# A graph network's node stage moved into its first edge sweep, its first gathers taken as raw rows, and its loops placed at instruction-block heads

## The chip, the core and the metric

The kernel runs on one core of a Trainium2 chip. The engines of that core are PE (matrix products and transposes), DVE and ACT (elementwise work and reductions), POOL (here little more than the issuer of the indirect DMAs that gather rows) and SP (issuer of plain DMAs). Each runs its own program; they meet through semaphores. The metric is the device time of one execution in microseconds (us).

## What is computed

12500 nodes with 128 features, 200000 edges sorted by target. Two layers, cut from the reference:

```python
h = jnp.maximum(_layernorm(x), 0.0)
# layer 0
neigh = segment_sum(h[src], dst, N_NODES)
rst = (1.0 + eps[0]) * h + neigh
x = x + relu(relu(rst @ W1 + b1) @ W2 + b2)
h = jnp.maximum(_layernorm(x), 0.0)
# layer 1: hn = _layernorm(h) * gamma + beta
t = gelu(concatenate([hn[src], edge_vector], 1) @ Wt + bt)
q = hn[dst] @ Wq + bq;  k = t @ Wk + bk
attn = sum(k * q) * edge_weight / sqrt(128)
a = exp(attn - segment_max(attn)[dst]);  a = a / (segment_sum(a)[dst] + 1e-16)
x = x + h + gelu(segment_sum(a * (t @ Wv + bv)))
```

The product `concatenate([hn[src], edge_vector]) @ Wt` is split: a row per node (`hn @ Wt[:128] + bt`, called A or source rows) is gathered per edge, and the edge half is a product of its own.

## The kernel before

**Tiling.** Edges are padded to 98 chunks of 2048 (16 columns of 128 edges, `COLS`; 8 blocks of 256, `BPC`). Nodes are padded to 98 tiles of 128 rows, in 14 groups of 7 (`GT`). A block's targets lie in a window of 40 nodes (`WIN`), whose start comes from the data. Everything is float32.

**Stages, one after the other.** (1) `constants`. (2) `node_norm`: the 14 groups are normalised, the rows h written to DRAM (`h_rows`), and (1+eps)·h, turned, is laid into the accumulator `acc` (features by nodes, on chip). (3) `edge_tables`: window starts from the targets. (4) `gin_sweeps`, the first sweep: per chunk SP loads the chunk's indices (L548) and 1 MB of turned edge features (L550); POOL waits in front of the chunk (`hold`, L500) and gathers 2048 rows of h by 16 indirect DMAs (L506); PE multiplies the edge features by their half of Wt (L572) and sums the gathered rows into windows with a one-hot matrix (L583); ACT copies the edge products (L602) and stores 1 MB of them for the second sweep (L610); DVE builds the one-hot (L467) and adds the 8 windows of sums to `acc` (L629). (5) `node_mid`: from `acc`, per group, the two products of layer 0, the residual, two normalisations, A, the query-key rows `qk` and their bias `ck`; it writes `residual_rows`, `source_rows`, `qk_cols`, `qk_bias_cols`. (6) `attention_sweeps`, the second sweep, which gathers source rows per edge (the same L500 and L506) and does layer 1 with a running maximum. (7) `node_end`.

**What sets the order.** Each engine runs a handwritten step per chunk, with peeled steps and a loop of four chunks (`over_chunks` L85, its loop L94; `over_stages` L102, its loop L110). Chunk n uses gather buffer n mod 4 and other buffers n mod 2. In `gin_sweeps` SP waits for the buffer's last gather before an index load and for `product` of the chunk before, in front of the edge load; POOL waits for its indices and for the sums of four chunks before. PE does the products of chunk n, then the sums of chunk n-1. Around the sweeps lies a loop over window passes (`Fori(0, span + 1, WIN)`), run once here; at its head all semaphores are cleared between barriers, and `next_windows` makes the window tables before any engine of the sweep starts.

Of the kernel before, what the change touches and what calls it, by code (L numbers as in the profile page):

```python
# [61 lines left out]
PEEL = 4  # L62
assert TILES % (2 * GT) == 0 and NBLK % PB == 0 and NCH % 4 == 2 and HALF <= 512

def wait(eng, sem, value):

    if isinstance(value, int) and value <= 0:
        return
    eng.wait_ge(sem, value)  # L70

class Chunk:
# [3 lines left out]
    def __init__(self, base, n):  # L77

        self.j, self.k = n % 2, n % 4
        self.c = n if base is None else 4 * base + n  # L80
        self.h = n // 2 if base is None else 2 * base + n // 2
        self.g = n // 4 if base is None else base + n // 4
        self.last = base is None and n == NCH - 1

        self.two_before = (n - 2) % 4, (n - 2) // 4 + 1 if base is None else base + (n - 2) // 4 + 1  # L85

def over_chunks(eng, step):
# [13 lines left out]
def over_stages(eng, step):  # L102

    def at(base, n):
        step(*(Chunk(base, n - k) if base is not None or 0 <= n - k < NCH else None for k in range(4)))

    for n in range(PEEL):
        at(None, n)
    with eng.Fori(0, (NCH - PEEL - 2) // 4) as i:  # L110
        for n in range(PEEL, PEEL + 4):
            at(i, n)
    for n in range(NCH - 2, NCH + 3):
# [8 lines left out]
def build_gnn(nc, a):  # L122

    with ExitStack() as ctx:
        def sb(name, shape, dt=F32):
# [22 lines left out]
            "span": sb("span", [1, 1], I32),  # L148
            "eps1": sb("eps1", [P, 1]),
            "spare": sb("spare", [1, 1]),  # L150
        }
        constants(nc, a, g)
        node_norm(nc, a, g, h0)
        edge_tables(nc, a, g, first)
        span = nc.values_load(g["span"][0:1, 0:1], min_val=0, max_val=N)
        gin_sweeps(nc, a, g, h0, ew, first, span)
        node_mid(nc, a, g, res, arow, qk, ck)
# [6 lines left out]
class Stage:  # L164
# [22 lines left out]
    def clear(self, gathers=False):  # L187

        self.nc.all_engine_barrier()  # L190
        if gathers:
            self.nc.gpsimd.dma_reset()
            self.nc.all_engine_barrier()
        for s in self.sems:
            self.nc.sync.sem_clear(s)
# [3 lines left out]
def constants(nc, a, g):  # L199

    with ExitStack() as ctx:
        st = Stage(nc, ctx, "constants")
        iota_i = st.sb("iota_i", [P, WIN], I32)
        zeroed, identity_ready, iota_ready = st.sem("zeroed"), st.sem("identity_ready"), st.sem("iota_ready")
        eps_in, ones_ready, float_ready = st.sem("eps_in"), st.sem("ones_ready"), st.sem("float_ready")
        with nc.Block() as block:

            @block.sync
            def _(sp):
                sp.dma_start(g["eps1"][:, :], a["eps"].to_broadcast([P, 1])).then_inc(eps_in, 16)  # L210

            @block.gpsimd
            def _(gp):
                gp.memset(g["ident"][:, :], 0.0).then_inc(zeroed, 1)
                gp.iota(iota_i[:, :], pattern=[[1, WIN]], base=0, channel_multiplier=0).then_inc(iota_ready, 1)
                gp.wait_ge(zeroed, 1)
                gp.affine_select(out=g["ident"][:, :], in_=g["ident"][:, :], compare_op=ALU.not_equal, fill=1.0,
                                 base=0, pattern=[[-1, P]], channel_multiplier=1).then_inc(identity_ready, 1)
                gp.wait_ge(identity_ready, 1)

            @block.vector
            def _(v):
                v.memset(g["ones"][:, :], 1.0).then_inc(ones_ready, 1)
                v.wait_ge(iota_ready, 1)
                v.tensor_copy(g["iota"][:, :], iota_i[:, :]).then_inc(float_ready, 1)
                v.wait_ge(eps_in, 16)
                v.tensor_scalar(g["eps1"][:, :], g["eps1"][:, :], 1.0, None, ALU.add).then_inc(float_ready, 1)
                v.wait_ge(float_ready, 2)
                v.wait_ge(ones_ready, 1)
        st.clear()  # L230

NORM_STEPS = ("stats", "held", "means", "var", "std", "rstd", "shift")

def norm_steps(st, name):
    return {**{k: st.sem(f"{name}_{k}") for k in NORM_STEPS}, "spare": st.sb(name + "_spare", [1, 1])}

def norm_moments(v, x, m, s, G):  # L240

    for t in range(GT):
        v.bn_stats(m["stats"][:, t, :], x[:, t, :]).then_inc(s["stats"], 1)
    wait(v, s["stats"], (G + 1) * GT)

    wait(v, s["held"], G)
    v.tensor_tensor(s["spare"][:, :], m["eps"][0:1, 0:1], m["eps"][0:1, 0:1], ALU.mult).then_inc(s["held"], 1)
    for t in range(GT):
        v.bn_aggr(m["mv"][:, t, :], m["stats"][:, t, :]).then_inc(s["means"], 1)  # L250
    wait(v, s["means"], (G + 1) * GT)
    v.tensor_scalar(m["var"][:, :], m["mv"][:, :, 1], LN_EPS, None, ALU.add).then_inc(s["var"], 1)

def norm_root(act, m, s, G):
    wait(act, s["var"], G + 1)
    wait(act, s["rstd"], G - 1)
    act.activation(m["std"][:, :], m["var"][:, :], ACT.Sqrt).then_inc(s["std"], 1)

def norm_scales(v, m, s, G):

    wait(v, s["std"], G + 1)
    v.reciprocal(m["rstd"][:, :], m["std"][:, :]).then_inc(s["rstd"], 1)
    wait(v, s["rstd"], G + 1)
    v.scalar_tensor_tensor(out=m["shift"][:, :], in0=m["mv"][:, :, 0], scalar=-1.0, in1=m["rstd"][:, :],
                           op0=ALU.mult, op1=ALU.mult).then_inc(s["shift"], 1)

def norm_buffers(st, g):  # L270
    return [{"stats": st.sb(f"stats{u}", [P, GT, 6]), "mv": st.sb(f"mv{u}", [P, GT, 2]), "eps": g["eps1"],
             **{k: st.sb(f"{k}{u}", [P, GT]) for k in ("var", "std", "rstd", "shift")}} for u in range(2)]

def node_norm(nc, a, g, h0):

    with ExitStack() as ctx:
        st = Stage(nc, ctx, "node_norm")
        x, h = st.two("x", [P, GT, D]), st.two("h", [P, GT, D])
        m = norm_buffers(st, g)  # L280
        hT = [st.ps(f"hT{u}", (P, 1024)) for u in range(2)]
        x_in, h_out = st.sem2("x_in"), st.sem2("h_out")
        s = norm_steps(st, "n")
        h_ready, hT_ready, acc_ready = st.sem("h_ready"), st.sem("hT_ready"), st.sem("acc_ready")
        x_rows = a["x"].rearrange("(g t p) d -> g p t d", t=GT, p=P)
        h_rows = h0.rearrange("(g t p) d -> g p t d", t=GT, p=P)
        st.clear()
        block = ctx.enter_context(nc.Block())

        def pairs(eng, step):  # L290

            for u in range(2):
                step(u, 0, u)
# [1087 lines left out]
```

## Time and profile before

| | us |
|---|---|
| runs (3) | 6301.05, 6318.57, 6340.52; median 6318.57 |
| profiled execution | 6306.47; its span 6304.0 |
| busy PE / POOL / DVE / ACT in it | 3285 / 3137 / 1858 / 1304 |
| granted TensorE clock, mean | 0.655 of full speed |

Times in the trace run from the start of the span. A stage is read by the lines of its instructions; where an engine stands idle, the trace names what its wait ended with: another engine's instruction, a DMA, "remote" (a semaphore whose giver it does not resolve), or "issue" (nothing that the profile shows).

### The profile page before, as it was taken

Reading aid. Unit: us, or ns where it says so; the run is one execution under the profiler, and the core shown is the slowest. Engines: PE = TensorE matmul, PEld = TensorE weight load, DVE = VectorE, ACT = ScalarE, POOL = GpSimd, SP = SyncE. Lnnn points to the kernel's source line nnn. Section 1 sums busy time; section 2 is a strip of 40 time slices with the busy share of each in tenths; the row PEclk is TensorE's granted clock in tenths of the full one; section 3 lists DMA queues with packets and bytes.
Section 4 is the critical chain, followed back from the end, with each engine's and each line's share of the span. In section 5 each row is a group of like instructions: output and inputs, shape, how many; then the busy total and the mean of one; then the engine's idle time right before and its main releaser. Section 6 shows DMA issues by size and latency. Waiting matters only on the chain. (4 is left out here: it accounts for less than half of the span.)

```text
span 6304.0 us, 72968 instructions
## 1 busy us (share of the span) xinstructions
PE 3285.1 (52%) x20056; PEld 2917.3 (46%) x20057; DVE 1858.1 (29%) x5996; ACT 1303.5 (21%) x2114; POOL 3136.5 (50%) x3343
## 2 busy tenths in 40 slices
PE   2343444434444444465455665656555566656564
PEld 2343444434444444432444554555455555545454
DVE  3000100100010000154344444444444444444443
ACT  3000001000000100153222222222222222222223
POOL 0666655656566566402454544555544455555540
PEclk9556556556555655687566766666666666676767
DMA  4343434434344434423222222222222222222223
GB/s 123 98 130 115 136 111 128 129 112 125 120 130 124 134 110 121 118 88 98 68 82 80 83 79 73 76 81 81 81 80 74 74 81 81 81 81 81 81 66 84
DMA packets 364892, 614.69 MB, mean 98 GB/s; under 512 B 109604, under 2 KB 237335, under 8 KB 339624
## 3 DMA queue, kind: packets, MB, share of 16 engines
q1 hardware_dynamic: 237284, 298.04, 16.8%
q0 software_dynamic: 100352, 205.72, 12.2%
q10 hardware_dynamic: 27076, 109.29, 4.2%
q14 instruction: 160, 1.31, 0.1%
q8 instruction: 20, 0.33, 0.0%
HBM read 477.54 MB, written 135.23 MB: 97 GB/s over the span
## 5 line engine op out<-in xcount | busy, mean ns | idle before, releaser
L506 POOL DMA_INDIRECT attention_t<-source_rows,attention_idx x1568 | 1568.8, 1000 | 487.4 <-issue 487.4
L506 POOL DMA_INDIRECT gin_hs<-h_rows,gin_idx x1568 | 1497.1, 955 | 493.0 <-issue 491.2
L572 PE MATMUL gin_ew_ps<-gin_wt_edge,gin_evT 128*128 128x128 f32 x3136 | 651.3, 373 | 1128.4 <-issue 810.4
L572 PEld LDWEIGHTS gin_ew_ps<-gin_wt_edge,gin_evT 128*128 128x128 f32 x3136 | 584.1, 276 | 1190.8 <-issue 857.7
L1003 PE MATMUL attention_sc_q<-attention_qw,attention_tT 128*128 x3136 | 610.8, 361 | 978.7 <-ACT attention_tT L1084 491.1
L1003 PEld LDWEIGHTS attention_sc_q<-attention_qw,attention_tT 128*128 128x128 f32 x3136 | 558.0, 268 | 1035.9 <-issue 1035.7
L500 POOL TENSOR_TENSOR spare<-ones 1x1 f32<-1x1 f32 x196 | 50.7, 259 | 1706.2 <-PE attention_sum_ps L1040 1013.0
L629 DVE TENSOR_TENSOR acc<-acc,gin_sums 128x40 f32 x784 | 154.5, 197 | 2278.8 <-PE gin_sums L583 1181.4
L602 ACT ACTIVATE gin_ews<-gin_ew_ps 128x512 f32<-128x512 f32 x392 | 231.1, 598 | 2316.6 <-remote 1663.0
L583 PE MATMUL gin_sums<-gin_hot,gin_hs 128*128 128x40 f32 x3136 | 521.5, 332 | 256.6 <-issue 252.2
L583 PEld LDWEIGHTS gin_sums<-gin_hot,gin_hs 128*128 128x128 f32 x3136 | 526.1, 256 | 242.7 <-issue 238.6
L1040 PE MATMUL attention_sum_ps<-attention_e_hot,attention_t 128*128 128x96 f32 x3136 | 608.0, 381 | 15.8 <-issue 15.6
L1040 PEld LDWEIGHTS attention_sum_ps<-attention_e_hot,attention_t 128*128 128x128 f32 x3136 | 588.8, 293 | 37.1 <-issue 36.7
L1084 ACT ACTIVATE attention_tT<-attention_tT_ps 128x512 f32<-128x512 f32 x392 | 231.9, 597 | 1439.0 <-remote 1156.9
L988 PE MATMUL attention_tT_ps<-ident,attention_t 128*128 128x128 f32 x1568 | 299.4, 323 | 236.1 <-ACT attention_t L1079 155.8
L1216 DVE TENSOR_TENSOR attention_below<-attention_masked,attention_row_bank 128x80 f32<-128x80 f32 x784 | 126.9, 233 | 947.3 <-PE attention_row_bank L1027 606.8
L1079 ACT ACTIVATE attention_t<-attention_t 128x512 f32<-128x512 f32 x392 | 243.4, 628 | 488.5 <-DVE attention_t L1123 467.5
L988 PEld LDWEIGHTS attention_tT_ps<-ident,attention_t 128*128 128x128 f32 x1568 | 215.2, 167 | 266.8 <-issue 221.2
L1200 DVE TENSOR_TENSOR attention_mnew<-attention_mnew,attention_row_bank 1x40 f32 x784 | 143.9, 184 | 613.0 <-issue 386.2
L1123 DVE TENSOR_TENSOR attention_t<-attention_t,attention_ews 128x512 f32<-128x512 f32 x392 | 245.4, 687 | 81.0 <-issue 58.7
L1140 DVE TENSOR_TENSOR attention_biased<-attention_sc_q,attention_cw 128x80 f32<-128x80 f32 x784 | 130.9, 234 | 131.6 <-issue 87.6
L922 POOL MEMSET rows<- 1x12928 f32 x1 | 10.9, 10863 | 297.8 <-POOLq L640 297.8
(137 smaller groups left out, 2974.2 us busy)
## 6 DMA issues: line engine op xcount, KB each, us to landing
gin_evT<-in_edge_attr_cols SPq DMA_DIRECT2D x98, 1024.0 KB
edge_products<-gin_ews ACTq DMA_DIRECT2D x98, 1024.0 KB
attention_ews<-edge_products SPq DMA_DIRECT2D x392, 256.0 KB
gin_hs<-h_rows,gin_idx POOLq DMA_INDIRECT x1568
attention_t<-source_rows,attention_idx POOLq DMA_INDIRECT x1568
attention_qw<-qk_cols SPq DMA_DIRECT2D x98, 160.0 KB
attention_cw<-qk_bias_cols SPq DMA_DIRECT2D x98, 132.0 KB
attention_fade<-fades SPq DMA_DIRECT2D x98, 132.0 KB
```

The lines of the kernel that those rows point to most:

```text
L506: gp.indirect_dma_start(out=out[:, k, :], out_offset=None, in_=rows[:, :], compute_op=op, in_offset=bass.IndirectOffsetOnAxis(ap=idx[:, k: ...
L572: mm = pe.matmul(ew_ps[q % 2][:, k * P:(k + 1) * P], evT[f.j][:, at:at + P], wt[:, :], start=True, stop=True)
L583: mm = pe.matmul(sums[j][:, b * WIN:(b + 1) * WIN], hs[bk.k][:, k, :], hot[j][:, k, :], start=(k % SUB == 0), stop=(k % SUB == SUB - 1))
L602: act.activation(ews[f.j][:, 4 * q:4 * q + 4, :].rearrange("p k d -> p (k d)"), ew_ps[q % 2][:, :], ACT.Copy).then_inc(ew_sb, 1)
L629: v.tensor_tensor(g["acc"][:, bass.ds(at, WIN)], g["acc"][:, bass.ds(at, WIN)], sums[bk.j][:, b * WIN:(b + 1) * WIN], ALU.add).then_inc(ad ...
L988: mm = pe.transpose(tT_ps[q % 2][:, k * P:(k + 1) * P], t[f.k][:, 4 * q + k, :], g["ident"][:, :])
L1003: mm = pe.matmul(sc_ps[:, o:o + WIDE], tT[q % 2][:, (n % 4) * P:(n % 4 + 1) * P], qw[j][:, bass.ds(off, WIDE)], start=True, stop=True)
L1040: mm = pe.matmul(sum_ps[:, bass.ds(off, WIDE)], t[bk.k][:, k, :], e_hot[j][:, k, :], start=False, stop=True, skip_group_check=True)
L1079: act.activation(x, x, ACT.Gelu).then_inc(s["t_sb"], 1)
L1084: act.activation(tT[q % 2][:, :], tT_ps[q % 2][:, :], ACT.Copy).then_inc(s["tT_sb"], 1)
L1123: v.tensor_tensor(x, x, ews[q][:, :, :], ALU.add).then_inc(s["summed"], 1)
L1200: v.tensor_tensor(some, some, row_bank[0:1, b * WIN:(b + 1) * WIN], ALU.max).then_inc(s["raised"], 1)
```

## The change

**The node stage moves into the first sweep.** `constants`, `node_norm`, `edge_tables` and `node_mid` go. `head` builds the tables and loads the node weights (12 small loads beside the edge weight). Then every step of the sweep also works on one window of 256 rows (`MW`, two tiles) whose start, `spot`, is computed from the targets and read into a register by SP and PE; the 98 windows overlap, and a later one writes the rows of an earlier one again. The window passes through six stages in as many steps (f, bk, p1, p2, r4, a5): load x and normalise, add (1+eps)·h by a product of its own, W1 and W2, residual, normalise twice, A, query, key, and the stores. Five more steps drain the pipeline behind the last chunk.

**Normalised rows for the gathers** are made in steps 0 and 1 (`NODE_PARTS = (6, 8)` groups). The first four chunks (`RAW`) gather rows of x itself, chunk 0 already in `head`, and DVE and ACT normalise them in place (`edge_rows`). POOL's gather of chunk 4 waits for all groups. Behind the sweep POOL gathers chunk 0's raw rows once more, for a further pass.

**Loops.** `engine_loop` puts a loop's body at the head of an instruction block and hints the jump back. SP loads indices one chunk earlier (`ahead=1`). `next_windows` runs inside the sweeps' blocks, and POOL's first gather of the second sweep uses indices loaded at the very start. The second sweep and `node_end` are otherwise as before.

The core of the diff, parts of `gin_sweeps` and the loops:

```diff
+def engine_loop(eng, start, end):
+    return eng.bass.Fori(start, end, engines=[eng.engine], hint_back_edge=True, head_slot={eng.engine: 0})
...
-def over_stages(eng, step):
+def over_stages(eng, step, deep=4, peel=PEEL, ahead=0):
...
-    with eng.Fori(0, (NCH - PEEL - 2) // 4) as i:
+    with engine_loop(eng, 0, (NCH - peel - 2) // 4) as i:
...
+                    def step(a1, f, p0, p1, p2, r4, a5):
+                        if a1 and (a1.at is None or a1.at > 4):
+                            wait(sp, gathered[a1.k], landed(Chunk(a1.base, a1.n - 4)))
+                            sp.dma_start(idx[a1.k][:, :], src[bass.ds(a1.c, 1)].rearrange("a p k -> p (a k)")).then_inc(idx_in[a1.k], 16)
...
+                        if p0:
+                            m = p0
+                            at = spot(sp, x_reg, g, m.c)
+                            wait(sp, s["x1"], m.c - 1)
+                            sp.dma_start(x[m.j][:, :, :], rows_at(a["x"], at)).then_inc(x_in[m.j], 16)
...
+                            if f.at == RAW:
+                                for u in range(2):
+                                    gp.wait_ge(h_out[u], 16 * (GROUPS // 2))
...
+                            gather_chunk(gp, idx[f.k], a["x"] if f.at is not None and f.at < RAW else h0, hs[f.k], gathered[f.k])
+                    over_stages(gp, step, 6, MID_PEEL)
+
+                    gp.wait_ge(sums_ready, NCH - 1)
+                    gather_chunk(gp, g["idx0"], a["x"], hs0, raw0_again)
...
+                    def first_product(m):
+                        at = spot(pe, u_reg, g, m.c)
+                        wait(pe, added, (m.c + 1) * BPC)
+                        wait(pe, s["u_sb"], m.c)
+                        pe.matmul(u_ps, W["W1"][:, :], g["acc"][:, bass.ds(at, MW)], start=True, stop=False)
+                        wait(pe, s["zT"], m.c + 1)
+                        pe.matmul(u_ps, W["W1"][:, :], zT[:, :], start=False, stop=True).then_inc(s["u_ps"], 1)
...
+                    def step(f, bk, p1, p2, r4, a5):
+                        if p2:
+                            turn(p2)
+                        if p1:
+                            turn_own(p1)
+                            first_product(p1)
+                        if f:
+                            edge_product(f, 0)
+                        if p1:
+                            second_product(p1)
+                        if p2:
+                            by_source(p2)
+                        if f:
+                            edge_product(f, 1)
+                            edge_product(f, 2)
+                        if p2:
+                            by_target(p2)
+                        if f:
+                            edge_product(f, 3)
+                        if bk:
+                            add_rows(bk)
```

**PE in the loop of the first sweep, before.** The loop's head and its first chunk; L572 are edge products, L583 sums of gathered rows, L70 semaphore waits against registers.

```order
L94 UNCONDITIONAL_BRANCH
L94 ISA
L70 ISA
L572 MATMUL gin_ew_ps<-gin_wt_edge,gin_evT 128x128 x8
L70 REGISTER_ALU
L572 MATMUL gin_ew_ps<-gin_wt_edge,gin_evT 128x128 x4
```

**PE there in the changed kernel.** One step of the loop from its first product to its sums; L688 and L690 are the W1 products, L703 W2, L718 A, L722 query, L727 and L728 key and its bias, L667 edge products, L680 sums. Four transposes stand ahead (L711, L696).

```order
L688 MATMUL gin_uy_bank<-acc,gin_w_W 128x256
L690 MATMUL gin_uy_bank<-gin_n_zT,gin_w_W 128x256
L77 ISA
L667 MATMUL gin_ew_ps<-gin_w_edge,gin_evT 128x128 x4
L703 MATMUL gin_uy_bank<-gin_w_W,gin_n_u 128x128 x2
L718 MATMUL gin_ta_bank<-gin_w_Wt,gin_n_hT 128x128 x2
L722 MATMUL gin_qk_bank<-gin_n_hT,gin_w_Wq 128x256
L667 MATMUL gin_ew_ps<-gin_w_edge,gin_evT 128x128 x4
L77 REGISTER_ALU
L667 MATMUL gin_ew_ps<-gin_w_edge,gin_evT 128x128 x4
L727 MATMUL gin_qk_bank<-gin_n_q,gin_w_WkT 128x256
L728 MATMUL gin_c_bank<-gin_n_q,gin_c_bk 1x256
```

Between the four quarters of the edge products, which stood side by side, now stand the node products; the sums stay last.

**SP in the loop, before.** One chunk: the index load and the edge load, each behind a wait.

```order
L548 ISA
L548 DMA gin_idx<-in_src_chunks 128x16
L70 REGISTER_ALU
L550 ISA
L550 DMA gin_evT<-in_edge_attr_cols 128x2048
```

**SP there in the changed kernel.** One chunk up to the store of A; the stores of `qk_cols`, `qk_bias_cols` and `residual_rows` follow, each behind a wait (`spot` is loaded into a register three times a step, L426).

```order
L600 ISA
L600 DMA gin_idx<-in_src_chunks 128x16
L77 REGISTER_ALU
L603 ISA
L603 DMA gin_evT<-in_edge_attr_cols 128x2048
L426 REGISTER_ALU
L426 TENSOR_LOAD pos
L611 ISA
L611 DMA gin_x<-in_x 128x2x128
L426 TENSOR_LOAD pos
L620 ISA
L620 DMA source_rows<-gin_A 128x2x128
```

Behind the index and edge loads of a chunk now stand one load and four stores, and the next index load waits behind them.

## Rows read from the trace of the kernel before

**Rows 1.** Page: the span in 40 slices.

```profile
PE   2343444434444444465455665656555566656564
...
POOL 0666655656566566402454544555544455555540
PEclk9556556556555655687566766666666666676767
```

**Rows 2.** Busy time by stage: stretch, length, then PE, PEld, DVE, ACT, POOL (instructions), clock, DMA share.

```profile
6.00:104.00 98.00, 24.55 (x98) 18.98 (x98) 36.48 (x252) 56.23 (x127) 0.00 (x0) 1.00 0.45 131
...
140.00:2666.00 2526.00, 1139.65 (x6272) 1092.15 (x6272) 232.05 (x880) 231.07 (x392) 1515.28 (x1665) 0.59 0.41 122
2666.00:2940.00 274.00, 171.14 (x714) 96.98 (x714) 137.87 (x561) 146.42 (x294) 10.62 (x1) 0.81 0.32 96
2940.00:2965.00 25.00, 2.98 (x4) 1.16 (x4) 13.07 (x9) 1.28 (x1) 9.44 (x6) 0.50 0.07 19
2965.00:6200.00 3235.00, 1889.82 (x12606) 1657.00 (x12607) 1380.06 (x4138) 824.33 (x1196) 1600.01 (x1665) 0.68 0.28 78
```

**Rows 3.** Timeline of POOL: start, length, instruction, idle time before and its releaser.

```profile
159.73 0.18 POOL L500 TENSOR_TENSOR spare<-ones 1x1 f32<-1x1 f32 x1
...
179.80 0.18 POOL L500 TENSOR_TENSOR spare<-ones 1x1 f32<-1x1 f32 x1
...
229.49 0.18 POOL L500 TENSOR_TENSOR spare<-ones 1x1 f32<-1x1 f32 x1 [9.54 <-remote]
...
2611.57 0.18 POOL L500 TENSOR_TENSOR spare<-ones 1x1 f32<-1x1 f32 x1
...
2630.68 0.94 POOL L506 DMA_INDIRECT gin_hs<-h_rows,gin_idx  x1 [0.30 <-issue]
...
2963.87 0.18 POOL L500 TENSOR_TENSOR spare<-ones 1x1 f32<-1x1 f32 x1 [15.23 <-DMA attention_idx<-in_src_chunks]
2964.21 0.98 POOL L506 DMA_INDIRECT attention_t<-source_rows,attention_idx  x1 [0.15 <-issue]
```

**Rows 4.** Groups of instructions, 400 to 2600 us: count, busy, mean, idle before, releasers.

```profile
L506 POOL DMA_INDIRECT gin_hs<-h_rows,gin_idx x1370 | 1309.2, 956 | 431.7 <-issue 430.2 <-DMA gin_idx<-in_src_chunks 0.9 <-remote 0.6
L500 POOL TENSOR_TENSOR spare<-ones 1x1 f32<-1x1 f32 x86 | 16.3, 190 | 443.8 <-DMA gin_idx<-in_src_chunks 353.2 <-remote 89.9
```

**Rows 5.** Waits, 400 to 2600 us: total, times, longest.

```profile
ACT gin_ews L602 <- remote: 1447.0, 116, 43.8
DVE acc L629 <- PE gin_sums L583: 1071.3, 48, 52.8
POOL spare L500 <- DMA gin_idx<-in_src_chunks: 353.2, 26, 15.5
```

**Rows 6.** Busy time in 20 us slices of the sweep (columns as in rows 2).

```profile
940.00:960.00 20.00, 18.70 (x137) 18.40 (x138) 4.75 (x18) 5.75 (x10) 8.01 (x10) 0.84 0.73 234
960.00:980.00 20.00, 6.19 (x15) 4.22 (x15) 0.00 (x0) 0.12 (x1) 15.26 (x18) 0.50 0.50 158
980.00:1000.00 20.00, 5.61 (x24) 5.07 (x24) 2.40 (x9) 2.29 (x4) 11.17 (x13) 0.50 0.14 36
1000.00:1020.00 20.00, 8.50 (x52) 7.91 (x52) 2.38 (x9) 0.60 (x1) 15.26 (x18) 0.67 0.51 158
1020.00:1040.00 20.00, 5.89 (x28) 6.02 (x28) 0.00 (x0) 0.60 (x1) 12.08 (x13) 0.50 0.17 46
```

**Rows 7.** Timeline of DVE: the sweep's last sums.

```profile
2660.14 2.49 DVE L629 TENSOR_TENSOR acc<-acc,gin_sums 128x40 f32 x8 [3.10 <-PE gin_sums L583]
```

**Rows 8.** Timeline of DVE across one loop end of the attention sweep.

```profile
3766.44 0.49 DVE L1161 TENSOR_TENSOR attention_xm<-attention_masked 128x320 f32<-128x320 f32 x1
3769.51 2.54 DVE L1123 TENSOR_TENSOR attention_t<-attention_t,attention_ews 128x512 f32<-128x512 f32 x4 [2.58 <-issue]
```

**Rows 9.** Waits, 2965 to 6170 us, and DVE's group behind the loop end.

```profile
POOL spare L500 <- PE attention_sum_ps L1040: 1013.0, 89, 16.0
...
L1123 DVE TENSOR_TENSOR attention_t<-attention_t,attention_ews 128x512 f32<-128x512 f32 x392 | 245.4, 687 | 81.0 <-issue 58.7 <-DMA attention_t<-source_rows,attention_idx 22.3
```

More of the change, by code:

```diff
@@ L185, in sem2, with renew, done @@
         return [self.sem(f"{name}_{j}") for j in range(2)]
-    def clear(self, gathers=False):
-        self.nc.all_engine_barrier()
[L191 to L195, printed above, removed]
-        self.nc.all_engine_barrier()
-def constants(nc, a, g):
+    def renew(self):
+        self.nc.gpsimd.dma_reset()
+        self.done()
+    def done(self):
+        numbers = sorted(s.num for s in self.sems)
+        at = 0
+        while at < len(numbers):
+            end = at
+            while end + 1 < len(numbers) and numbers[end + 1] == numbers[end] + 1:
+                end += 1
+            self.nc.sync.sem_clear(range(numbers[at], numbers[end] + 1))
+            at = end + 1
+        self.nc.all_engine_barrier()
@@ L230, in constants @@
[L230 to L252, printed above, removed]
@@ L363, in edge_tables @@
[L363 to L367 removed]
+        idx_in, acc_ready = st.sem("idx_in"), st.sem("acc_ready")
         by_block = st.sb("by_block", [PB, KB, BLOCK], I32)
@@ new lines, in next_windows @@
+    v.tensor_scalar(g["start"][:, :], g["start"][:, :], float(WIN), None, ALU.add).then_inc(w["tables"], 1)
+    v.wait_ge(w["spread"], 2)
+    for k in range(2):
+        v.tensor_tensor(g["rel"][:, k * half:(k + 1) * half, :], g["dst"][:, k * half:(k + 1) * half, :],
+                        bank[k][:, 0:half].unsqueeze(2).to_broadcast([P, half, SUB]),
+                        ALU.subtract).then_inc(w["tables"], 1)
+    v.wait_ge(w["tables"], 6)
+    v.tensor_copy(g["spot"][:, :], g["spots"][1][:, :]).then_inc(w["tables"], 1)
@@ L463, in onehot_op, with spread_starts, spot @@
+    v.wait_ge(w["tables"], 7)
+def spread_starts(pe, g, w, capped, bank):
+    half = NBLK // 2
+    pe.wait_ge(w["capped"], 1)
+    for k in range(2):
+        pe.matmul(bank[k][:, 0:half], g["ones"][0:1, :], capped[:, k * half:(k + 1) * half],
+                  start=True, stop=True).then_inc(w["spread"], 1)
+    pe.wait_ge(w["tables"], 7)
+def spot(eng, reg, g, c):
+    eng.load([reg], g["pos"][0:1, bass.ds(c, 1)])
+    return eng.snap(reg, min_val=0, max_val=NP - MW)
 def onehot_op(v, g, out, c, op=ALU.is_equal):
@@ L537, in gin_sweeps @@
+        one = lambda rows, G: rows[G:G + 1].rearrange("a p t d -> p (a t) d")
+        groups = [range(sum(NODE_PARTS[:n]), sum(NODE_PARTS[:n + 1])) for n in range(len(NODE_PARTS))]
+        assert sum(NODE_PARTS) == GROUPS
+        landed = lambda m: 16 * COLS * (m.g + (1 if m.k else 0))
+        rows_at = lambda rows, at: rows[bass.ds(at, MW), :].rearrange("(t p) d -> p t d", p=P)
         with nc.Fori(0, span + 1, WIN):
-            st.clear(gathers=True)
-            next_windows(nc, g, st, w, hs[0][:, :, :].rearrange("p k d -> p (k d)"))
@@ new lines, in add_sums @@
+                    def add_sums(bk):
+                        load_bases(v, dve_regs, g, bk.c)
+                        for b in range(BPC):
+                            at = window(v, dve_regs[b])
+                            if b == 0:
+                                wait(v, sums_ready, bk.c + 1)
+                            if b == 0:
+                                wait(v, s["u_ps"], bk.c - 1)
+                            wait(v, added, bk.c * BPC + b)
+                            v.tensor_tensor(g["acc"][:, bass.ds(at, WIN)], g["acc"][:, bass.ds(at, WIN)],
+                                            sums[bk.j][:, b * WIN:(b + 1) * WIN], ALU.add).then_inc(added, 1)
```

917 lines of the change are left out of this document (485 added, 432 removed).

## Prediction

> **What bounds the kernel now.** I read the page's slices first, then busy time by stage, then POOL's timeline, and last the waits inside the first sweep. The slices show two long stretches, and no engine is full in either: PE stands at 4 to 6 tenths, POOL at 4 to 6, and the granted clock is mostly in the middle [rows 1]. By stage, the first sweep is 2526 us, the node stage behind it 274 us, the setup of the second sweep 25 us, the second sweep 3235 us [rows 2]. In the first sweep PE is busy 1140 of 2526 us and POOL 1515, so neither is the bound by its sum alone.
>
> POOL's timeline gives the pace. Two chunks whose gathers wait for nothing start at 159.73 and 179.80, so 20.1 us is what POOL needs for one chunk (16 indirect DMAs at 0.956 us with 0.31 us of issue between). Chunk 4 starts at 229.49 and chunk 97 at 2611.57: 2382 us for 93 chunks, 25.6 us each [rows 3]. The 5.5 us that are left agree with what POOL waits in front of a chunk: 443.8 us in 86 chunks, 5.2 each [rows 4].
>
> What fills those 5.5 us is seen in slices. In 100 us PE runs 137, 15, 24, 52 and 28 matmul records: 256, just the four chunks' 64 each. One slice of 20 us carries 54% of them, at 18.7 us busy; in the other four POOL issues for 11 to 15 us of 20, and PE, ACT and DVE crawl [rows 6]. ACT stands up to 43.8 us and DVE up to 52.8 us behind work that needs far less [rows 5]. So the sweep alternates: POOL gathers some two chunks, the others hardly move, then POOL waits for an index load (353.2 us in 26 waits [rows 5]) while they catch up at full rate. The transfers are not the limit: the DMA share falls to 0.14 and 0.17 in slow slices [rows 6] and is 0.41 in the mean [rows 2]. Why the others crawl the trace does not say; I use only that they do. From this the rule I forecast by: a chunk costs POOL's 20.1 us plus what the others still need when POOL stands, so work added to PE, ACT and DVE inside the sweep is not free although each is under half busy.
>
> **The change, part by part.** The sum is made against the profiled execution, 6306 us; it is 12 us under the median of the runs, 6319.
>
> *Node stage removed from behind the sweep.* The last gather of the first sweep ends at 2631.6 and the second sweep's first gather starts at 2964.2: 332.6 us [rows 3]. After the change there remain the last chunk's sums, which end at 2662.6, 31 us behind that gather [rows 7]; five drain steps of the node pipeline; and the second sweep's tables. A drain step is a chain of some eight handoffs through PE, ACT and DVE for two tiles. Before, a tile cost 274/98 = 2.8 us with everything in flight [rows 2], so two tiles cost 5.6 us at least; I take 6 us a step, 30 us. Tables and first issue I take at the old setup's 25 us [rows 2]: the large memsets leave POOL, but the tables still go first. POOL's new second gather of chunk 0's raw rows (16 issues, 20 us) lies beside the drain. So 31 + 30 + 25 = 86 us remain: **-245 us**, with bounds -270 (the steps at half) and -200.
>
> *Start.* Chunk 4's gather starts at 229.5 [rows 3]. It now needs all 14 groups of normalised rows, which took 98 us by themselves, ACT being busy 56 and DVE 36 [rows 2]. They run in steps 0 and 1 beside the gathers of chunks 1 to 3, and ACT and DVE also normalise 4 chunks of 16 landed columns, by the old stage's 56/98 and 36/98 us a tile some 9 and 6 us a chunk. The edge tables, in the 36 us between 104 and 140 [rows 2], now go first, so groups begin near 35 us. If they keep their pace, chunk 4 starts near 135 (-95); if the crawl beside POOL's gathers holds them as long as it did the other engines, near 230 (0). I take 185: **-45 us**.
>
> *Node work per step.* Each of the 98 steps works on a window of 256 rows, two tiles, so the 98 tiles are computed about twice. In the old stage a tile cost PE 171.1/98 = 1.75, DVE 1.4 and ACT 1.5 us [rows 2]; two tiles make 3.5, 2.8 and 3.0 us, and the node's own rows, normalised again, add two transposes on PE. By records it is alike: 22 more matmul records at the fast slice's 137 in 20 us are 3.2 us [rows 6]. If all of it fell where POOL stands, the chunk would cost 3.7 us more; if all of it fell beside the gathers, nothing. Against it stands the index load, which SP now issues one chunk earlier: of the 353.2 us in 26 waits for it, 4.1 us per chunk, some goes [rows 5]. What waits next is the sums of four chunks before, for POOL's four buffers; that is PE's work and mostly late too, so I credit a third of it less rounding, 1.2 us. Net +2.5 us for 94 chunks: **+235 us**. Bounds: 0, and the second sweep's pace of 3235/98 = 33.0 us [rows 2], +7.4 us or +690: there PE, with 19 us busy per chunk, is what POOL waits for (1013 us in 89 waits [rows 9]). The changed sweep, by 1140/98 + 3.5 to 4 = 15 to 16 us of PE, lies between the two sweeps and nearer the second in PE, nearer the first in DVE (2.4 + 3 to 5, against 14).
>
> *What the added waits hold up.* PE's first product waits for the sums of the step before to be added on DVE (8 adds, 2.5 us [rows 7]); behind it on PE stand this chunk's edge products and sums. PE covers a part of it with four transposes, so less than 2.5 us of a step is exposed; that lies inside the bounds. SP's stores wait for ACT and DVE, and behind them stand the next index and edge loads; with the crawl a late store delays a gather. Each step adds 5 transfers of about 0.5 MB together to some 3 MB; at a DMA share of 0.41 [rows 2] I cost them at nothing, and had they no cover, at a sixth of that share.
>
 POOL waits for PE at 89 of 98 chunks there, PE for ACT and DVE, so most of it is on the path: **-40 us** (0 to -59). First sweep: no such gap is charged.
>
> Sum: 6306 - 245 - 45 + 235 - 40 = 6211, put at 6210 us.
>
> **Rivals.**
> (1) *Hidden.* The extra work runs beside POOL and the earlier index load gives back what it costs, +0.5 us per chunk: 6306 - 330 + 47, some 6025. For it: no engine is over half busy; against: rows 6.
> (2) *The sweep takes the second sweep's pace.* POOL then waits for PE's sums at nearly every chunk, and each gather's crawl stretches a longer step. It decides from +3.5 us per chunk (330/94); at +5, midway between 25.6 and 33.0 with PE's weight, it gives 6306 - 330 + 470 = 6446, slower by 2%; at the full +7.4, some 6670. For it: the handoffs per step rise from about 10 to 30, and the crawl delays each; against: DVE has about half the second sweep's work.
> (3) *The jump back is not helped.* DVE's loop body in the first sweep grows, counted in the two programs, from 119 to 252 instructions for four chunks, so it may get the gap that the second sweep's DVE has: 23 x 2.58 = +59, and the -40 is lost: 6310, no change. For it: the gap stands where the body is long (434) and not in the old first sweep. The Trainium skill, "Runtime: NRT & Kernel Launch", section "Instruction fetch mechanics", says that fetching ahead is sequential and that a taken branch out of the fetched window waits for its target; by that rule the body's length decides, and this trace agrees with its 2.58 us.
>
> **How the numbers follow.** My forecast has 0.40 (its own range 6130 to 6300, from -30 on the start and +1 us per chunk to either side), (1) 0.15, (2) 0.35, (3) 0.10. About 1% is what a measurement of this kernel can tell from no change, here 6243 to 6370. Faster: 0.32 of the forecast and (1), 0.47. Same: 0.08 of the forecast, (3), and 0.03 of (2): 0.21. Slower: 0.32. The range from 5980 to 6520 takes in (1), (3) and the nearer half of (2); left out is some 0.05 below and 0.13 above, where the sweep goes past +5.8 us per chunk.
>
> **What would show it.** Right: the first sweep's holds 28 us apart (25.6 before), chunk 4's gather near 185, some 86 us between the sweeps' gathers, no idle time of DVE at the loop end. Rival 1: holds 26 apart and fewer waits for the index load. Rival 2: holds 30 to 33 apart, waits of POOL for the first sweep's sums. Rival 3: 2.6 us of issue on DVE at loop ends of the first sweep. The prediction is wrong if the crawl beside gathers changes: if it goes, the sweep nears 20 to 22 us and the time 5800; if the longer SP order brings it to more of the cycle, (2) comes true.

## The result, and the profile after

The changed kernel is slower: 6612.04 us (median of 10 runs, 6571.56 to 6645.7) against 6336.3 us (6301.05 to 6374.04), a ratio of 1.043 with a 95% interval of 1.039 to 1.047. The prediction was 6210 us in a range of 5980 to 6520. The profiled execution has a span of 6578.1 us, 274 more than before. Its slices, as in [rows 1]:

```profile
PE   1365665656656565566455666665555565555565
...
POOL 3255455554544544544445544545444444444540
PEclk5566666666666666666566666666676666666766
```

PE is busier over the first half and POOL less; POOL's dip in the middle, the old node stage, is gone. By stage (start, first sweep from chunk 4's wait to the last gather, what lies between the sweeps, second sweep; columns as in [rows 2]):

```profile
34.00:211.00 177.00, 26.29 (x109) 22.38 (x110) 46.10 (x283) 57.24 (x144) 46.61 (x51) 0.53 0.41 128
211.00:3098.00 2887.00, 1695.15 (x8025) 1494.13 (x8023) 661.25 (x2997) 734.08 (x1819) 1453.90 (x1598) 0.62 0.40 119
3098.00:3196.00 98.00, 67.83 (x300) 54.71 (x300) 27.01 (x126) 32.32 (x83) 15.40 (x18) 0.59 0.28 83
3196.00:6431.00 3235.00, 1840.92 (x12428) 1603.73 (x12429) 1383.78 (x4123) 820.83 (x1175) 1587.66 (x1665) 0.68 0.27 77
```

What lies between the sweeps fell to 98 us from 332.6 [rows 3], and the first sweep grew by far more. POOL's timeline, with the waits ahead of chunk 4, of two chunks in the middle, of chunk 97, of the second gather of chunk 0 and of the second sweep:

```profile
211.54 0.18 POOL L501 TENSOR_TENSOR spare<-ones 1x1 f32<-1x1 f32 x1 [115.94 <-DMA h_rows<-gin_hg]
...
2559.62 0.18 POOL L501 TENSOR_TENSOR spare<-ones 1x1 f32<-1x1 f32 x1 [12.26 <-PE gin_sums L680]
...
2592.45 0.18 POOL L501 TENSOR_TENSOR spare<-ones 1x1 f32<-1x1 f32 x1 [12.41 <-PE gin_sums L680]
...
3077.54 0.18 POOL L501 TENSOR_TENSOR spare<-ones 1x1 f32<-1x1 f32 x1 [12.32 <-issue]
...
3149.25 0.94 POOL L507 DMA_INDIRECT gin_hs<-in_x,idx  x1 [51.12 <-PE gin_sums L680]
...
3195.51 0.18 POOL L501 TENSOR_TENSOR spare<-ones 1x1 f32<-1x1 f32 x1 [26.60 <-POOLq L233]
```

From chunk 4 to 97 it is (3077.54 - 211.54)/93 = 30.8 us a chunk, against 25.6 [rows 3]. The account of the 274 us, hold by hold: start -18 (211.5 against 229.5); first sweep +5.2 x 93 = +484; from chunk 97's hold to the second sweep's first, 118.0 against 352.3, -234; in the second sweep the first four chunks +10 and the others, 32.72 against 32.48 us each, +22; the end +11.

What POOL waits for in the first sweep (groups and a wait, 400 to 2900 us, as in [rows 4, 5]):

```profile
L507 POOL DMA_INDIRECT gin_hs<-h_rows,gin_idx x1311 | 1252.7, 956 | 430.4 <-issue 430.4
...
L501 POOL TENSOR_TENSOR spare<-ones 1x1 f32<-1x1 f32 x82 | 15.0, 183 | 801.6 <-PE gin_sums L680 801.6
```

```profile
PE gin_uy_bank L688 <- DVE acc L935: 143.0, 81, 2.1
```

A gather costs the same 956 ns. The wait for the index load is gone; at all 82 chunks POOL now waits for PE's sums, 9.8 us in the mean. No wait in this stretch that the trace resolves ends with a DMA. One chunk in slices of 3 us, from its first gather (columns as in [rows 2]):

```profile
2559.50:2562.50 3.00, 1.03 (x5) 0.63 (x5) 1.89 (x9) 0.47 (x1) 2.10 (x3) 0.50 0.55 224
2562.50:2565.50 3.00, 3.00 (x11) 2.64 (x12) 0.49 (x1) 0.93 (x2) 2.10 (x3) 0.50 0.16 44
2565.50:2568.50 3.00, 3.00 (x18) 2.95 (x18) 1.34 (x4) 0.60 (x1) 2.39 (x3) 0.65 0.23 61
2568.50:2571.50 3.00, 1.58 (x15) 1.39 (x13) 1.53 (x9) 0.77 (x2) 2.20 (x3) 1.00 0.43 127
2571.50:2574.50 3.00, 1.13 (x4) 0.28 (x4) 0.00 (x0) 0.00 (x0) 2.28 (x3) 0.99 0.20 52
2574.50:2577.50 3.00, 0.00 (x0) 0.00 (x0) 0.00 (x0) 0.00 (x0) 2.39 (x3) 0.50 0.46 110
2577.50:2580.50 3.00, 0.00 (x0) 0.00 (x0) 0.00 (x0) 0.00 (x0) 1.93 (x3) 0.50 0.17 44
2580.50:2583.50 3.00, 0.00 (x0) 0.00 (x0) 0.00 (x0) 0.61 (x2) 0.00 (x0) 0.50 0.23 66
2583.50:2586.50 3.00, 2.96 (x14) 2.97 (x15) 1.61 (x9) 2.98 (x9) 0.00 (x0) 0.50 0.03 3
2586.50:2589.50 3.00, 3.00 (x16) 3.00 (x16) 0.00 (x0) 1.36 (x4) 0.00 (x0) 0.50 0.95 218
```

Some 12 us after the first gather PE, DVE and ACT have all stopped, while POOL goes on issuing; they start again about 3 us after its last one. I take this for the crawl of [rows 6], here a standstill of 10 us. Of 93 chunks 57 take 30 us or more, mostly 32.8 as here; the others take about 27, and there the three stand for shorter times. What a step has not done by then, a quarter of the edge products, three of ACT's four copies of them, the sums and the second half of the node work, it does while POOL stands.

The granted clock adds to this. PE, which began its run of products at 2562.3, had it at the upper of its two levels (1.00, 2.4 GHz) from 2568.5; after the standstill it is at the lower (0.50, 1.2 GHz), and there the last edge products and all sums are done, 16 records in 3 us, and POOL waits for the end of these.

At a loop end of the second sweep DVE's gap is 0.16 us against 2.58 [rows 8]; the group behind it, and a wait for PE that is longer than before (606.8 us there):

```profile
3744.09 0.49 DVE L1273 TENSOR_TENSOR attention_xm<-attention_masked 128x320 f32<-128x320 f32 x1
3744.74 2.50 DVE L1235 TENSOR_TENSOR attention_t<-attention_t,attention_ews 128x512 f32<-128x512 f32 x4 [0.16 <-issue]
```

```profile
DVE attention_below L1328 <- PE attention_row_bank L1138: 880.5, 81, 17.6
```

### The profile page after: what moved, and what is told of

Same layout as the page of the kernel before. It is cut to its first block and busy times, and to the rows that moved or that the text cites. A ratio compares the mean times of both kernels' runs of the same rounds, so it can differ in the third digit from the quotient of the medians.

```text
span 6578.1 us, 83494 instructions
## 1 busy us (share of the span) xinstructions
PE 3708.8 (56%) x21400; PEld 3248.7 (49%) x21401; DVE 2184.5 (33%) x7734; ACT 1714.6 (26%) x3348; POOL 3121.9 (47%) x3356
## 5 line engine op out<-in xcount | busy, mean ns | idle before, releaser
L507 POOL DMA_INDIRECT attention_t<-source_rows,attention_idx x1552 | 1538.4, 991 | 481.4 <-issue 480.8
L507 POOL DMA_INDIRECT gin_hs<-h_rows,gin_idx x1504 | 1436.8, 955 | 493.4 <-issue 493.4
L1114 PE MATMUL attention_sc_q<-attention_qw,attention_tT 128*128 x3136 | 593.0, 352 | 1105.1 <-ACT attention_tT L1195 581.8
L1114 PEld LDWEIGHTS attention_sc_q<-attention_qw,attention_tT 128*128 128x128 f32 x3136 | 536.5, 259 | 1165.6 <-issue 1165.4
L667 PE MATMUL gin_ew_ps<-gin_w_edge,gin_evT 128*128 128x128 f32 x3136 | 556.7, 342 | 626.2 <-ACT gin_ews L759 541.7
L667 PEld LDWEIGHTS gin_ew_ps<-gin_w_edge,gin_evT 128*128 128x128 f32 x3136 | 536.1, 253 | 711.6 <-ACT gin_ews L759 583.6
L680 PE MATMUL gin_sums<-gin_hot,gin_hs 128*128 128x40 f32 x3136 | 662.8, 392 | 284.6 <-issue 273.2
L680 PEld LDWEIGHTS gin_sums<-gin_hot,gin_hs 128*128 128x128 f32 x3136 | 667.5, 319 | 284.8 <-issue 273.4
L476 DVE BATCH_NORM_STATS2 gin_m_stats<-gin_n_h 128x6 f32<-128x128 f32 x196 | 47.7, 285 | 826.7 <-ACT gin_n_h L823 790.1
L688 PE MATMUL gin_uy_bank<-acc,gin_w_W 128*128 x196 | 119.1, 711 | 243.2 <-DVE acc L935 238.1
```

Of the source, the lines that this page charges most:

```text
L507: gp.indirect_dma_start(out=out[:, k, :], out_offset=None, in_=rows[:, :], compute_op=op, in_offset=bass.IndirectOffsetOnAxis(ap=idx[:, k: ...
L667: mm = pe.matmul(ew_ps[q % 2][:, k * P:(k + 1) * P], evT[f.j][:, at:at + P], W["edge"][:, :], start=True, stop=True)
L680: mm = pe.matmul(sums[j][:, b * WIN:(b + 1) * WIN], hs[bk.k][:, k, :], hot[j][:, k, :], start=(k % SUB == 0), stop=(k % SUB == SUB - 1))
L1114: mm = pe.matmul(sc_ps[:, o:o + WIDE], tT[q % 2][:, (n % 4) * P:(n % 4 + 1) * P], qw[j][:, bass.ds(off, WIDE)], start=True, stop=True)
```

## The experiments

Paces are read from the first gathers of chunks 4 and 97, over 93 chunks. The groups of runs were on several chips; the kernel before took 6336, 6316, 6500, 6497 and 6325 us beside them, so a time is read by its ratio. The paces are not corrected for this: before_half_gather and the three runs with breaks belong to the group at 6500, after_pe_only and after_late_first to that at 6497. A label's first word names the kernel that was edited, "after" being the changed one. A ratio without an interval is of one run; runs without a ratio leave work out.

| run | first sweep, us a chunk | second sweep | us, and ratio to before |
|---|---|---|---|
| kernel before | 25.61 | 32.48 | |
| changed kernel | 30.82 | 32.72 | 6612, 1.043 |
| before_hint | 25.53 | 32.98 | 6348, 1.001 (0.997 to 1.005) |
| after_no_node | 25.52 | | 6109 |
| after_half_gather | 19.60 | | 5528 |
| before_half_gather | 14.86 | | 5495 |
| after_one_break | 31.14 | 32.50 | 6580, 1.012 |
| after_breaks | 29.05 | 30.66 | 6214, 0.957 (0.950 to 0.963) |
| before_breaks | 25.75 | 30.38 | 6162, 0.950 (0.944 to 0.955) |
| after_pause_short | 25.93 | 33.05 | 6128, 0.970 |
| after_pause | 25.70 | 32.57 | 6054, 0.956 |
| before_pause | 24.19 | 33.11 | 6202, 0.980 (0.972 to 0.989) |
| before_pause_both | 24.21 | 25.80 | 5519, 0.875 (0.869 to 0.882) |
| after_pause_both | 25.59 | 25.75 | 5387, 0.853 (0.847 to 0.859) |
| after_pe_only | 24.39 | | 6077 |
| after_late_first | 27.40 | | 6347, 0.977 |
| after_late_pause | 25.30 | 25.74 | 5367, 0.850 (0.845 to 0.855) |

**The loop ends alone**, in both of the engines' loops (L94, L110).

```diff
+def engine_loop(eng, start, end):
+    return eng.bass.Fori(start, end, engines=[eng.engine], hint_back_edge=True, head_slot={eng.engine: 0})
...
-    with eng.Fori(0, (NCH - PEEL - 2) // 4) as i:
+    with engine_loop(eng, 0, (NCH - PEEL - 2) // 4) as i:
```

> The kernel before with only its engine loops placed at block heads and their jump back hinted. The prediction's theory: the 2.58 us that DVE stands at each of 23 loop ends of the second sweep lie on the path, so 30 to 60 us less (0.5 to 0.9%). Rival, from the changed kernel's profile, where the gap is gone and the second sweep still takes 32.7 us a chunk: the gap is covered, no change within 0.3%.

No change: a ratio of 1.001. The gap was covered: DVE reaches the same wait for PE earlier, and stands there longer. Its group at that wait in the second sweep, first in the kernel before, then here:

```profile
L1216 DVE TENSOR_TENSOR attention_below<-attention_masked,attention_row_bank 128x80 f32<-128x80 f32 x784 | 126.9, 233 | 947.3 <-PE attention_row_bank L1027 606.8 <-remote 335.9 <-issue 4.6
L1220 DVE TENSOR_TENSOR attention_below<-attention_masked,attention_row_bank 128x80 f32<-128x80 f32 x776 | 123.5, 231 | 1018.0 <-PE attention_row_bank L1031 771.5 <-remote 246.5
```

The 56 us of issue that went ahead of DVE's group at the loop ends (58.7 [rows 9], 3.1 here) stand against 71 us more of this wait.

**The node work out of the steps.** Each engine's step skips it, so node rows are neither loaded nor computed nor stored there; the second sweep's four tables are filled with copies of x instead. One engine's step:

```diff
                     def step(f, bk, p1, p2, r4, a5):
+                        p1 = p2 = r4 = a5 = None
```

> The changed kernel with the node work left out of the first sweep's steps: node rows are not loaded, multiplied, normalised or stored there; the four tables that the second sweep reads are filled with copies of x behind the sweep, some 100 us that belong to the experiment. Read is the pace of the first sweep's holds. Theory A (node work adds to each step what falls outside the gathers): 25 to 26 us a chunk, as before. Theory B (the earlier index load alone, without node work, frees POOL): 21 to 23 us. Rival (the pace of 30.8 us has another cause than the node work, such as the loops or the buffers): 29 to 31 us.

25.52 us, theory A. So the node work costs 30.82 - 25.52 = 5.3 us a chunk, and the earlier index load, with loops and buffers, gives back 25.61 - 25.52 = 0.1. What POOL waits for in this run (400 to 2580 us):

```profile
L501 POOL TENSOR_TENSOR spare<-ones 1x1 f32<-1x1 f32 x84 | 17.1, 203 | 432.8 <-PE gin_sums L683 352.5 <-remote 76.7 <-issue 3.2
```

The wait for the index load [rows 4] is gone, and one for PE's sums of the same length has taken its place.

**Half the gathers, in both kernels,** from chunk 4 on; the other eight columns keep old rows. From the changed kernel's edit:

```diff
-                            gather_chunk(gp, idx[f.k], a["x"] if f.at is not None and f.at < RAW else h0, hs[f.k], gathered[f.k])
+                            cut = f.at is None or f.at >= RAW
+                            gather_chunk(gp, idx[f.k], h0 if cut else a["x"], hs[f.k], gathered[f.k], cols=range(8 if cut else COLS))
```

> The changed kernel, where from chunk 4 on POOL gathers 8 of a chunk's 16 columns in the first sweep (the other 8 keep old rows), with all other work in place. Theory A (PE, ACT and DVE stand still from about 11 us after a chunk's first gather until 3 us after its last one, so a step is the gathers' time plus what is left to do): with 10 us of gathers the standstill is never reached, and the pace falls from 30.8 to 20 to 23 us. Rival C (the step's own chain over PE, ACT and DVE takes the 30.8 us, POOL only waits for it): 29 to 31 us.

> The kernel before, where from chunk 4 on POOL gathers 8 of a chunk's 16 columns in the first sweep, as in the run of the changed kernel with half the gathers (19.6 us a chunk there). It measures how long the other engines need for a chunk while they move. Theory A (9 to 10 us moving and 16 us of standstill per chunk): the pace falls from 25.6 to POOL's own 10.1 us or little above, 10 to 12 us, so that the node work costs some 8 to 10 us of moving time a chunk and not the predicted 3.7. Rival (the node work costs what PE's products cost, 3.7 us): 15 to 16 us a chunk.

The changed kernel goes to 19.6 us with all its node work in place: rival C falls, the step's own chain takes 20 us, not 31, and the other 11 come with the second eight gathers. The kernel before goes to 14.9, near the rival and not to POOL's 10: its steps move for longer than theory A had them, and the node work adds 4.7 us of moving time, by two runs on different chips.

**A pause between the two runs of eight gathers.** POOL writes an unused row for 4 us (L653 below), later for 1.9 us; in the second sweep it makes ten one-element operations instead, 2.6 us. From the first sweep's edit:

```diff
+                            gather_chunk(gp, idx[f.k], rows, hs[f.k], gathered[f.k], cols=range(8))
+                            gp.memset(idle[:, :], 0.0).then_inc(held, 1)
+                            gather_chunk(gp, idx[f.k], rows, hs[f.k], gathered[f.k], cols=range(8, COLS))
```

> The changed kernel with 4 us of POOL's own work (a memset of an unused row) between the first and the second eight gathers of each chunk of the first sweep. Theory A with a standstill that follows on about 9 gathers without a break: no burst is longer than 10 us, the standstill goes or shrinks, and the pace falls from 30.8 to 25 to 28 us though POOL has 4 us more to do. If the standstill comes from the number of gathers whatever their spacing: 33 to 35 us. Rival C (the step's own chain is the bound): 30 to 31 us, the pause is hidden in POOL's waiting.

The pace falls to 25.7 though POOL has 4.1 us more to do. POOL's timeline in that run, and its slices from there (columns as in [rows 2]):

```profile
1999.84 0.95 POOL L507 DMA_INDIRECT gin_hs<-h_rows,gin_idx  x1 [0.30 <-issue]
2000.78 4.09 POOL L653 MEMSET gin_idle<- 1x4800 f32 x1
2005.04 0.95 POOL L507 DMA_INDIRECT gin_hs<-h_rows,gin_idx  x1 [0.16 <-issue]
```

```profile
2000.00:2003.00 3.00, 0.00 (x0) 0.00 (x0) 0.00 (x0) 0.00 (x0) 3.00 (x2) 0.68 0.29 85
2003.00:2006.00 3.00, 1.36 (x3) 0.59 (x4) 1.47 (x8) 1.89 (x5) 2.83 (x2) 0.50 0.27 88
2006.00:2009.00 3.00, 3.00 (x18) 2.27 (x16) 1.51 (x9) 1.85 (x7) 2.10 (x3) 0.68 0.34 90
2009.00:2012.00 3.00, 3.00 (x29) 3.00 (x29) 0.00 (x0) 1.61 (x5) 2.39 (x3) 1.00 0.89 197
```

The engines, at rest at 2000, start again about 3 us into the pause and run on through the next gathers.

> The changed kernel with the pause in the first sweep cut to 1.9 us. If the gap between the two runs of gathers only has to break them: 24 to 26 us a chunk. If it must let the gathers' transfers drain, as half of 4 us does not: 27 to 30 us.

25.9 us: 1.9 us do nearly as well, though by the ratio the longer pause is 1.5% quicker, one run each.

> The kernel before with 4 us of POOL's own work (a memset of an unused row) between the first and the second eight gathers of each chunk of the first sweep. Theory A (the standstill follows on an unbroken run of gathers): PE's 7.5 us of work fit beside the gathers, POOL is never waited for and sets the pace by its own 20.1 + 4.1 = 24.2 us against 25.6, some 100 us less. Rival (the kernel before loses its 5.5 us per chunk to the late index load alone, the standstill costs nothing): 24.2 us of POOL and then the same wait, 29 to 30 us a chunk, 300 to 400 us more.

24.19 us, the 20.1 and 4.1 us that POOL needs for itself: theory A, and the kernel before gains 2%.

> The same, and in the second sweep ten one-element operations of POOL (some 3 to 5 us) between the first and the second eight gathers of a chunk. Theory A: the second sweep, 32.3 us a chunk, loses a part of its standstill too: 26 to 29 us, so 300 to 600 us less in it. Rival (the second sweep is bound by its own chain over PE, ACT and DVE): 32 to 33 us.

> The changed kernel with both pauses. Against the kernel before with both pauses it says what the change is worth once the standstill is out of the way. Theory A: first sweep 25.7 us a chunk (24.2 in the kernel before, so the node work costs some 1.5 us a chunk or 140 us), the saving behind the sweep of some 190 us stays: 50 to 100 us less than the kernel before with both pauses, and some 500 to 800 us less than the kernel before. Rival (the node work is dear by itself): slower than the kernel before with both pauses.

The second sweep falls from 32.5 to 25.8 us in either kernel. With both pauses the changed kernel is the quicker, 0.853 against 0.875, 132 us: the change is a gain of some 2.4% with a pause in every chunk. Its node work then costs 25.6 - 24.2 = 1.4 us a chunk, over a first sweep that goes at POOL's own pace.

**Breaks of 0.5 us.** Two one-element operations of POOL after every eight or every four gathers:

```diff
+                            for q in range(4):
+                                for n in range(2 if q else 0):
+                                    hold(gp, g, held, 7 * (f.c - 1) + (q - 1) * 2 + n + 1)
+                                gather_chunk(gp, idx[f.k], a["x"] if f.at is not None and f.at < RAW else h0, hs[f.k], gathered[f.k], cols=range(4 * q, 4 * q + 4))
```

> The changed kernel with one short break in both sweeps: two one-element operations of POOL (0.5 us) between the first and the second eight gathers of a chunk. If a mere break in the run of gathers keeps the standstill off: first sweep 22 to 26 us a chunk, second 24 to 26. If time has to pass for something to drain: near the 30.8 and 32.7 us of the changed kernel.

> The changed kernel with three such breaks of 0.5 us a chunk, after every four gathers, in both sweeps. If short breaks do: POOL's own 21.6 us or the step's 19.6 us set the pace, 21.6 to 24 us a chunk in the first sweep, and the time goes to 5100 to 5400 us. If they do not: 6400 to 6600 us.

> The kernel before with the same three short breaks in both sweeps. If short breaks do: 21.6 us a chunk in the first sweep (POOL's own), and the changed kernel with breaks is 100 to 200 us under it or, should the node work then show, level with it. If they do not: 6250 to 6350 us.

One break leaves the paces where they were (31.1 and 32.5 us), and in the same place 1.9 us bring 25.9: what matters is how long the pause is. Still, the run with one break took 1.012 of the kernel before beside it, where the changed kernel took 1.043 on other chips, so up to 3% of gain is not excluded. Three breaks take 1.8 us off the changed kernel's first sweep and 2 off both second sweeps, none off the first sweep of the kernel before; by the ratios they are worth 8% of the changed kernel's time (1.043 to 0.957) and 5% of that before.

**What in the node work is dear.** First PE's node products alone, on fixed operands, without the other engines' node work; then all the work, with the first product behind a quarter of the edge products, and ACT's order to suit:

```diff
                         if p1:
                             turn_own(p1)
+                        if f:
+                            edge_product(f, 0)
+                        if p1:
                             first_product(p1)
                         if f:
-                            edge_product(f, 0)
+                            edge_product(f, 1)
                         if p1:
                             second_product(p1)
```

> The changed kernel without node work on ACT, DVE and SP, but with PE's 22 node matmul records per step, on fixed operands and without waits; the second sweep's tables are filled with copies of x as in the run without node work. Theory P (PE's products make the cost): near the 30.8 us of the changed kernel, 29.5 to 31. As predicted for PE alone: 25.5 + 3.7 = 29.2. Theory H (the handoffs make it): 25.5 to 27.5 us a chunk.

> The changed kernel with the first product moved behind the first quarter of the edge products (ACT's order follows), so that DVE's adding of the last sums is covered on PE. Theory H: the 1.8 us that PE waits for DVE each step go, 28.5 to 29.5 us a chunk. Theory P: the wait is replaced by another, 30 to 31 us.

PE's 22 records alone cost nothing: 24.4 us against 25.5 without them. The moved product gives back 3.4 of the 5.3 us, and that kernel took 6347 us beside 6497 of the kernel before, one run each. Both speak for the handoffs and against PE's products; the node work of ACT and DVE went out with the handoffs in after_pe_only and was not run by itself. The 3.4 us are more than the wait that was covered (143 us in 82 steps, 1.7 us, above). Work that is done sooner is also less work left behind the standstill, and with the moved product the standstill breaks up too: from 600 to 2400 us PE, DVE and ACT stand together for 5 us or more 29 times in the changed kernel and never in after_late_first, whose longest such stretch is 3.6 us.

The granted clock differs between these runs as well. PE's sums, 32 a chunk in every run, from 400 to 2450 us in the changed kernel, after_no_node, after_pe_only and after_late_first:

```profile
L680 PE MATMUL gin_sums<-gin_hot,gin_hs 128*128 128x40 f32 x2144 | 452.0, 390 | 170.6 <-issue 170.4
L683 PE MATMUL gin_sums<-gin_hot,gin_hs 128*128 128x40 f32 x2528 | 417.8, 341 | 51.3 <-issue 51.0
L683 PE MATMUL gin_sums<-gin_hot,gin_hs 128*128 128x40 f32 x2720 | 359.5, 286 | 200.6 <-issue 199.7
L680 PE MATMUL gin_sums<-gin_hot,gin_hs 128*128 128x40 f32 x2422 | 441.7, 342 | 423.1 <-issue 421.9
```

That is 6.7, 5.3, 4.2 and 5.8 us a chunk, at granted clocks of 0.62, 0.58, 0.70 and 0.67 in the stretch. So up to 1.5 of the 5.3 us and up to 0.9 of the 3.4 can be the same sums done at another clock, and PE's extra records cost nothing in a run where the sums became 1.1 us shorter. No run kept the clock alike, so its part and that of the handoffs are not separated.

> The changed kernel with the first product moved behind an edge product and with the pauses in both sweeps. Theory: the order costs only where the standstill cuts a step; with the pause the first sweep nears POOL's own 24.2 us, 24.2 to 24.8 against 25.6, some 100 us less than with the pauses alone. Rival (the handoffs cost by themselves): 25 to 26 us, no difference, ratio to the kernel before 0.85 as with the pauses alone.

25.3 against 25.6, and a ratio of 0.850 against 0.853: as the rival had it, with the pause the order is worth nothing clear of the noise, while without it it is worth 3.4 us. The theory's 24.2 to 24.8 us were missed; the 1.1 us that are left over POOL's 24.2 are a cost that neither pause nor order removes. So most of the handoffs' cost comes with the standstill, and a part does not.

## Why the prediction failed

- **What bounds the kernel.** The reading was right: POOL's time plus what the others still need when it stands. The half gathers and the pauses show both parts, and that the crawl beside an unbroken run of POOL's gathers, not the amount they transfer, is what costs.
- **Node work per step, +2.5 us a chunk, +235 us.** This is the step that failed. It measured +5.2, +484 us, and 249 of the 369 us by which the profiled execution missed the sum (6580 - 6211) are here. Both of its terms were off. The 3.7 us were PE's products at PE's own price; the node work measured 5.3, and PE's products alone cost nothing. What the forecast did not price is the order in which PE, ACT and DVE hand the work to each other beside the gathers, which only its rival 2 named (handoffs up from about 10 to 30 a step): 3.4 us came back by moving one product. The other 1.9 us are not divided between further handoffs and ACT's and DVE's own work, and in both parts the clock's share is open. The credit of 1.2 us for the earlier index load came to 0.1: its wait went, and a wait for PE's sums took its place in full. That next wait was named, and yet credited.
- **PE's time in it** was too small as well: 18.0 us a chunk (1695.15 in 94) against the forecast 15 to 16. The rows that it came from were at clocks of 0.81 and 0.84 [rows 2, 6], but the first sweep had 0.59 before [rows 2] and has 0.62 now, and the price was not converted.
- **What the added waits hold up.** The first product's wait for DVE was put at under 2.5 us and left in the bounds as if it were small. It measured 1.7 us, and moving it was worth 3.4; my reading is that it stands at the head of the few microseconds in which a step can move. SP's added transfers were put at nothing, and no wait that the trace resolves ended with a DMA.
- **Node stage removed, -245 us.** -234 by the holds: right. Behind it the second sweep's first four chunks took 10 us longer, which was not tested, and its steady pace 0.24 us a chunk more, no more than second sweeps without a pause differ among these runs (32.5 to 33.1 us in the table, leaving out the groups at 6497 and 6500).
- **Start, -45 us.** -18, inside the bounds: chunk 4 waited 115.94 us for the normalised rows. That the crawl held these, as the upper bound had it, agrees with the runs with pauses in the first sweep, where chunk 4's first gather starts at 187 to 190 and not at 212.
- **Loop ends, -40 us.** Nothing. The gap went, and as much appeared in front of PE. That POOL waits for PE does not put every engine that PE waits for on the path. Rival 3 did not come: at its loop ends the first sweep's DVE shows 0.5 us of issue and not 2.6, though its body is twice as long. The Trainium skill ("Runtime: NRT & Kernel Launch", "Instruction fetch mechanics") says that a taken branch whose target lies outside the fetched window waits until the target is there. This trace agrees so far as the gap of 2.58 us goes to 0.16 with the loop at a block's head and the jump hinted.
- **Rivals.** Rival 2 came true by its second mark, POOL waiting for the first sweep's sums, and by its first in the mean: 30.8 us, made of holds mostly 32.8 apart and the others about 27, where it had 30 to 33. Its price was right too: +5.2 a chunk gives some 6465 us, and the 6580 - 6465 = 115 us beyond it come from the terms at the start (27), at loop ends (40), behind the sweep (11), in the second sweep (32) and at the end (11), which the sum had as larger savings or at nothing; 5 us go off again, as 94 chunks at +5.2 are 489 us and 484 were measured. The range ended where the sweep would be 5.8 us dearer with all savings whole.

## What to carry to other kernels

When engines stand still beside a burst of another engine's issues, as here, price added work by how much of a step gets done between two standstills; its waits then count and its busy time may not. Take the price of TensorE's work from rows at the clock of the stretch that it moves into. An idle gap is worth its length only if its removal leaves no other wait in its place; look which wait ends next before crediting it. A pause on the issuing engine is a cheap test of such a burst, and here it gained more than any other edit.

## What was not expected of the hardware

Beside sixteen indirect gathers issued in 20 us PE, ACT and DVE come to a standstill in the changed kernel, from 11 to 15 us after the first until 3 us after the last, and a pause of 1.9 us in their middle takes the first sweep from 30.8 to 25.9 us a chunk, while one of 0.5 us leaves it at 31.1. The gathers alone do not make the long standstill: with the first product moved, beside the same sixteen, the three never stand together for more than 3.6 us (600 to 2400 us). The DMA share in the standstill is 0.17 to 0.46, so bandwidth does not look short. In the long standstill shown PE waits for ACT's copy (403.7 us in 49 waits from 400 to 2900 us) and ACT for a giver that the trace does not resolve (836.9 us in 101); what holds that up no run showed. The second sweep, which neither kernel touches in this respect, gains most: 32.5 to 25.8 us a chunk with a pause of 2.6 us.
